# Attention tail queries of two heads in one score tile, and one order table per batch

## The edit

The 32 tail queries of both heads of a pair stand in one stationary operand of 64 columns, with zeros where a head's queries would meet the other head's keys. Its score tile has 64 rows and six matmuls, in place of two tiles of 32 rows and four matmuls each. The tile is turned once, in T0 of the even head, so a pair has 9 S units and 11 T units in place of 10 and 12; T0's copies now carry the columns of both heads. Four more copies of 64 partitions by 32 columns build the operand. The tail of the even head now lies ahead of its other columns, that of the odd head behind them. T1 to T5 wait for the head's four full tiles alone. The order of each engine is a literal table for a whole batch in place of the two patterns.

```diff
-ATTN_STAGES = {
-    "tensor": ("S0 p2 p3 E0 p4 S1 T0 T1 S2 T2 E1 Q T3 E2 S3 P0 T4 Y E3 S4 T5 E4 P1",
-               "S0 E0 p2 p3 Q p4 E1 T0 S1 T1 S2 T2 E2 S3 T3 P0 T4 Y S4 T5 E3 E4 P1"),
...
+ATTN_ORDER = {
+    "tensor": (
+        "S0.0 V0 V1 Q1.0 V2 S0.1 S0.2 V3 S0.3 S0.4 V4 S1.0 Q1.1 S1.1 T0.0 T0.1 S1.2 T0.2 S1.3 T0.3 S2.0 "
+        "T0.4 T0.5 P0.0 P0.1 S2.1 S2.2 P0.2 T1.1 P0.3 T1.2 P0.4 Q2.0 T1.3 Y0 P1.0 T1.4 S2.3 T1.5 S2.4 "
+        "P1.1 P1.2 Q2.1 P1.3 S3.0 P1.4 T2.0 T2.1 S3.1 T2.2 Y1 S3.2 T2.3 P2.0 S3.3 T2.4 P2.1 S4.0 T2.5 "
...
+        qd = sb("at_qd", [P, 2, 2, 2 * NT], F32R)
+        prob = sb("at_prob", [P, 2, NTILE - 1, N])
+        prob_t = sb("at_prob_t", [P, N])
...
+            tail = pt_h[NT:2 * NT] if low else pt_h[0:NT]
             if i == 0:
-                return [(dst[:, 0:4, NX:N], bank[:, 0:P].rearrange("p (t n) -> p t n", n=NT)),
-                        (tail[:, 4, NX:N], bank[0:NT, P:P + NT])]
-            return [(dst[:, i - 1, 0:NX] if i <= 4 else tail[:, 4, 0:NX], bank[0:TQ[i - 1], :])]
+                def ends(x):
+                    return x.rearrange("p t (c n) -> p t c n", n=NT)[:, :, 0:N // NT + 1:N // NT, :]
+                return [(ends(dst[:, 0:4, :]), bank[:, 0:8 * NT].rearrange("p (t c n) -> p t c n", c=2, n=NT)),
+                        (ends(tail[:, 4:5, :]), bank[0:NT, 8 * NT:10 * NT].rearrange("p (t c n) -> p t c n", c=2, n=NT))]
+            return [(dst[:, i - 1, NT:N] if i <= 4 else tail[:, 4, NT:N], bank[0:TQ[i - 1], :])]
...
                 for dst, src in ((q_s[a, p % 2, 0], qk_h[a, 0]), (q_s[z, p % 2, 0], q_l[a]),
-                                 (q_s[z, p % 2, 1], qk_h[z, 0]), (q_s[a, p % 2, 1], q_l[z])):
+                                 (q_s[z, p % 2, 1], qk_h[z, 0]), (q_s[a, p % 2, 1], q_l[z]),
+                                 (qd[a, p % 2, 0, 0:NT], qk_h[a, 0, NX:N]), (qd[a, p % 2, 1, 0:NT], q_l[a, NX:N]),
+                                 (qd[z, p % 2, 0, NT:], qk_h[z, 0, NX:N]), (qd[z, p % 2, 1, NT:], q_l[z, NX:N])):
...
+                            if i == NTILE - 1:
+                                terms = [(qd[:, par, 0, :], qk_h[:, 1, k]), (qd[:, par, 1, :], qk_h[:, 1, k]),
+                                         (qd[:, par, 0, :], k_l[:, k])]
+                                for j, (lhs, rhs) in enumerate(terms):
+                                    last = pe.matmul(slot[0:tq, a, 0:HALF], lhs, rhs, start=(j == 0), stop=(j == 2))
+                                continue
...
-                        exp_ok.wait(pe, b, (n + 1) * NTILE)
+                        exp_ok.wait(pe, b, s_count(n, 3 if i else 4))
...
-                                last = pe.transpose(bank[0:kw, t * NT:t * NT + P],
-                                                    prob[:, n % 2, 4, t * P:t * P + kw], ident[:, :])
+                                last = pe.transpose(bank[0:kw, 2 * t * NT:2 * t * NT + P],
+                                                    prob_t[:, t * P:t * P + kw], ident[:, :])
...
-                            q = slice(a * HALF, (a + 1) * HALF)
+                            q = slice(n % 2 * NT + a * HALF, n % 2 * NT + (a + 1) * HALF)
```

More of the change, by code:

```diff
@@ L29 @@
 NTILE = len(TQ)
+TS = [128, 128, 128, 128, 2 * NT]
 HALF = N // 2
@@ L403, in take_wait @@
     eng.sem_inc(taken, 1)
-ATTN_STAGES = {
[6 rows of a table removed]
+ATTN_ORDER = {
+    "tensor": (
[12 rows of a table added]
+    "scalar": (
[9 rows of a table added]
+    "vector": (
[9 rows of a table added]
 }
 def attn_order(engine):
+    names = {"Q": "QK", "P": "PV", "R": "TR"}
     steps = []
[L427 to L437, removed]
-    return steps
[L441 to L453, removed]
+    for token in ATTN_ORDER[engine].split():
+        name = token.rstrip("0123456789.")
+        steps.append((names.get(name, name), *(int(i) for i in token[len(name):].split("."))))
+    return steps
 def attn_phase(nc, sem, h, lead, wo_d):
@@ L482, in attn_phase @@
         v_s = sb("at_v_s", [P, NTILE, NH, 2 * HD], F32R)
-        prob = sb("at_prob", [P, 2, NTILE, N])
-        pt_h, pt_l = sb("at_pt_h", [P, NTILE, N], F32R), sb("at_pt_l", [P, NTILE - 1, N], F32R)
+        qd = sb("at_qd", [P, 2, 2, 2 * NT], F32R)
+        prob = sb("at_prob", [P, 2, NTILE - 1, N])
+        prob_t = sb("at_prob_t", [P, N])
+        pt_h, pt_l = sb("at_pt_h", [P, NTILE, N + NT], F32R), sb("at_pt_l", [P, NTILE - 1, N + NT], F32R)
         o_s = sb("at_o_s", [P, NTILE * P])
@@ L502, in attn_phase @@
         proj_h, proj_l = Tally(sem("at_proj_h"), NH), Tally(sem("at_proj_l"), NH)
[L503 to L506, removed]
+        stacked = [Tally(sem(f"at_stacked{i}"), NP // 2 * 224) for i in range(2)]
+        max_ok = Tally(sem("at_max_ok"), NP * 9)
+        exp_ok = Tally(sem("at_exp_ok"), NP * 9)
+        ptr_h, ptr_l = Tally(sem("at_ptr_h"), NP * 11), Tally(sem("at_ptr_l"), NP * 11)
         o_out = Tally(sem("at_o_out"), NH)
@@ L515, in stack_count, with s_count, t_count, tail_rows @@
         def stack_count(p):
-            return (p + 1) // 2 * 160
+            return (p + 1) // 2 * 224
+        def s_count(n, i):
+            return n // 2 * 9 + n % 2 * 5 + i + 1
+        def t_count(n, i):
+            return n // 2 * 11 + n % 2 * 5 + i + 1
+        def tail_rows(n):
+            return slice(n % 2 * NT, (n % 2 + 1) * NT)
         def pair_before(p):
@@ L558, in wait_slot_free @@
                 "QK": lambda: (proj_l, qk_index[unit] + 1),
-                "S": lambda: (exp_ok, unit[1] * NTILE + unit[2] + 1),
+                "S": lambda: (exp_ok, s_count(*unit[1:])),
                 "Y": lambda: (added, unit[1] + 1),
@@ L569, in wait_bank_free @@
             if unit[0] == "T":
-                ptr_l.wait(eng, b, unit[1] * 6 + unit[2] + 1 - (ptr_l.per if k < 2 else 0))
+                ptr_l.wait(eng, b, t_count(*unit[1:]) - (ptr_l.per if k < 2 else 0))
             else:
@@ L575, in _ @@
         def _(sp):
-            stacked[0].start(sp, 160)
+            stacked[0].start(sp, 224)
             stacked[1].start(sp)
@@ L610, in _ @@
             pool.wait_ge(zero_ok, 2)
+            pool.memset(qd[HD:P, :, :, 0:NT].bitcast(F32), 0.0).then_inc(zero_ok, 1)
+            pool.wait_ge(zero_ok, 3)
+            pool.memset(qd[0:HD, :, :, NT:].bitcast(F32), 0.0).then_inc(zero_ok, 1)
+            pool.wait_ge(zero_ok, 4)
             pool.memset(rowsum[:, :, :], 1.0).then_inc(zero_ok, 1)
             pool.memset(pt_h[:, NTILE - 1, :].bitcast(F32), 0.0).then_inc(zero_ok, 1)
-            pool.memset(prob[:, :, NTILE - 1, :], 0.0).then_inc(zero_ok, 1)
+            pool.memset(prob_t[:, :], 0.0).then_inc(zero_ok, 1)
             pool.memset(v_s[:, NTILE - 1, :, :].bitcast(F32), 0.0).then_inc(zero_ok, 1)
@@ L660, in run @@
                         n, i = step[1:]
-                        tq = TQ[i]
-                        max_ok.wait(act, b, n * NTILE + i + 1)
-                        act.activation(prob[0:tq, n % 2, i, :].rearrange("p (a n) -> p a n", a=2),
+                        tq = TS[i]
+                        dst = prob[:, n % 2, i, :] if i < NTILE - 1 else prob_t[0:tq, :]
+                        max_ok.wait(act, b, s_count(n, i))
+                        act.activation(dst.rearrange("p (a n) -> p a n", a=2),
                                        slot_view(slot_of[step], tq, HALF), ACT.Exp, bias=negmax[0:tq, n, i:i + 1],
@@ L688, in run @@
                                 bank_full.wait(act, b, bank_of[step] + 1)
-                                src = banks[bank_of[step] % 2][0:TQ[t], 0:D]
-                            last = act.activation(scaled[0:TQ[t], n % 2, t - 2, :], src, ACT.Copy,
-                                                  scale=rinv[0:TQ[t], n, t:t + 1])
+                                src = banks[bank_of[step] % 2][tail_rows(n), 0:D]
+                            scale = rinv[:, n, t:t + 1] if t < 4 else rinv[tail_rows(n), n - n % 2, t:t + 1]
+                            last = act.activation(scaled[0:TQ[t], n % 2, t - 2, :], src, ACT.Copy, scale=scale)
                             if t >= 3:
@@ L695, in _ @@
             run(PRO[2:], -1)
-            act.wait_ge(zero_ok, 7)
+            act.wait_ge(zero_ok, 9)
             with act.Fori(0, NB) as b:
@@ L751, in run @@
                         n, i = step[1:]
-                        ptr_h.wait(dve, b, n * 6 + i + 1)
+                        ptr_h.wait(dve, b, t_count(n, i))
                         for (dst, src), (high, _) in zip(transposed(True, bank_of[step], i),
@@ L756, in run @@
                         last.then_inc(ptr_l.sem, 1)
-                        if i == 0:
-                            exp_ok.wait(dve, b, (n + 1) * NTILE)
+                        if i == 1:
+                            exp_ok.wait(dve, b, s_count(n, 3 if n % 2 else 4))
                             dve.reciprocal(rinv[:, n, :], rowsum[:, n, :]).then_inc(rinv_ok.sem, 1)
@@ L773, in _ @@
             run(PRO[2:], -1)
-            dve.wait_ge(zero_ok, 7)
```

(12 more changed lines are left out.)

## The computation

```python
h = jnp.concatenate([_L0_tok_ref(x, freq_bands, W), txt], axis=1)   # (8, 544, 192)
h = h + _L0_attn_ref(_layernorm(h), w_qkv, w_o)
h = h + _L0_ffn_ref(_layernorm(h), phi, w1, b1, w2, b2)

def _L0_attn_ref(x, w_qkv, w_o):
    qkv = jnp.einsum('bpv,havn->bhapn', x, w_qkv)
    q, k, v = qkv[:, :, 0], qkv[:, :, 1], qkv[:, :, 2]
    attn = softmax(jnp.einsum('bhqn,bhkn->bhqk', q, k) / sqrt(64))
    out = jnp.einsum('bhqk,bhkn->bhqn', attn, v)
    return jnp.einsum('bpi,ij->bpj', out.transpose(0, 2, 1, 3).reshape(b, p, h * n), w_o)
```

## Baseline

| | |
|---|---|
| Median of 3 runs | 2595.48 us (2594.13 to 2596.64) |
| Profiled execution, its own time | 2593.96 us |
| Span of the profiled execution | 2592.2 us |
| PE busy over the span | 2411.2 us (93%) |
| DVE busy | 1803.4 us (70%) |
| ACT busy | 1491.3 us (58%) |
| Mean granted TensorE clock | 0.987 |

### One profiled run, no edit

The page is one execution under the profiler, slowest core; times in us unless marked ns, Lnnn a source line. Parts: engine busy times, 40 slices in busy tenths (PEclk is TensorE's granted clock), DMA queues, the critical chain, the costliest instruction groups (busy, mean ns, idle before and its releaser), DMA issues. The chain is left out here.

```text
span 2592.2 us, 50050 instructions
## 1 busy us (share of the span) xinstructions
PE 2411.2 (93%) x16168; PEld 2231.4 (86%) x16168; DVE 1803.4 (70%) x3339; ACT 1491.3 (58%) x3165; POOL 248.2 (10%) x368
## 2 busy tenths in 40 slices
PE   8999999998989899898998989989789999999999
PEld 8999999997878788888887888888667987898788
DVE  8988888876867778686786867868565345535543
ACT  4444444436767677676776767767554345435442
POOL 0000000010111201011111111111110001001100
PEclk9999999999999999999999999999899999999999
DMA  3000000102212122221212212222300000000000
GB/s 140 21 20 16 20 20 16 31 23 62 66 45 66 45 55 55 48 63 45 66 45 61 59 45 57 53 58 66 130 1 7 6 0 6 6 6 0 6 6 6
DMA packets 52335, 100.48 MB, mean 39 GB/s; under 512 B 9264, under 2 KB 13872, under 8 KB 50864
## 3 DMA queue, kind: packets, MB, share of 16 engines
q1 hardware_dynamic: 52144, 98.11, 14.8%
HBM read 26.49 MB, written 3.34 MB: 12 GB/s over the span
## 5 line engine op out<-in xcount | busy, mean ns | idle before, releaser
L321 PE MATMUL tok_acc<-tok_w,tok_feat 128*128 128x192 f32 x3456 | 565.4, 327 | 10.0 <-ACT tok_feat L258 10.0
L321 PEld LDWEIGHTS tok_acc<-tok_w,tok_feat 128*128 128x128 f32 x3456 | 563.7, 191 | 11.3 <-issue 10.3
L663 ACT ACTIVATE at_prob<-at_slot,at_negmax 128x544 f32<-128x544 f32 (+1 forms) x480 | 340.5, 709 | 150.3 <-DVE at_negmax L748 146.4
L748 DVE TENSOR_REDUCE at_negmax<-at_slot 128x1 f32<-128x544 f32 (+1 forms) x480 | 342.6, 714 | 104.7 <-PE at_slot L847 98.1
L670 ACT ACTIVATE at_pt_h<-at_bank 128x512 fp32r<-128x512 f32 (+3 forms) x672 | 317.0, 487 | 91.7 <-PE at_bank L868 77.4
L868 PE MATMUL at_bank<-ident,at_prob 128*128 128x128 f32 (+1 forms) x1920 | 292.8, 275 | 45.2 <-DVE at_pt_h L755 24.4
L755 DVE TENSOR_TENSOR at_pt_l<-at_bank,at_pt_h 128x512 fp32r<-128x512 f32 (+1 forms) x480 | 290.2, 605 | 51.7 <-ACT at_pt_h L670 44.4
L846 PE MATMUL at_slot<-at_k_s,at_q_s 128*128 128x272 f32 (+1 forms) x960 | 291.9, 323 | 25.2 <-issue 15.5
L868 PEld LDWEIGHTS at_bank<-ident,at_prob 128*128 128x128 f32 (+1 forms) x1920 | 208.1, 132 | 89.7 <-issue 80.7
L628 POOL TENSOR_TENSOR h<-at_scaled,h 128x192 f32 (+1 forms) x288 | 162.8, 593 | 1096.7 <-ACT at_scaled L690 1096.7
L847 PE MATMUL at_slot<-at_k_z,at_q_s 128*128 128x272 f32 (+1 forms) x960 | 260.6, 290 | 0.0
(11 more groups left out here) (179 smaller groups left out, 4628.6 us busy)
## 6 DMA issues: line engine op xcount, KB each, us to landing
at_k_s<-at_qk_h SPq DMA_DIRECT2D x196, 136.0 KB, 2.4
at_q_s<-at_qk_h SPq DMA_DIRECT2D x98, 136.0 KB, 2.4
at_q_s<-at_q_l SPq DMA_DIRECT2D x98, 136.0 KB, 2.4
at_k_z<-at_k_l SPq DMA_DIRECT2D x98, 136.0 KB, 2.4
tok_x<-in_x_dram SPq DMA_DIRECT2D x40, 256.0 KB, 2.6
tok_w<-in_w_tok_dram SPq DMA_DIRECT2D x4, 1152.0 KB, 9.6
out_dram<-h SPq DMA_DIRECT2D x8, 384.0 KB, 2.7
at_stage<-in_w_qkv_dram SPq DMA_DIRECT2D x2, 1152.0 KB, 11.0
```

What stands on the lines that cost most here:

```text
L321: last = pe.matmul(acc[t][:, 0:D], feat[:, s, kind, jj, t * P:(t + 1) * P], w[:, k, :], start=(k == 0), stop=(k == NKU - 1))
L663: act.activation(prob[0:tq, n % 2, i, :].rearrange("p (a n) -> p a n", a=2), slot_view(slot_of[step], tq, HALF), ACT.Exp, bias=negmax[0:tq ...
L748: dve.tensor_reduce(negmax[0:tq, n, i:i + 1], slot_view(slot_of[step], tq, HALF), AXXY, ALU.max, negate=True).then_inc(max_ok.sem, 1)
```

## Measured

Faster: a run takes 3.7% less time than it did.

The kernel takes 2498.82 us (median of 4 runs, 2498.13 to 2499.76), against 2594.81 us in the same comparison: a ratio of 0.963, 95% interval 0.9613 to 0.9646, or 96.0 us less. The profiled execution spans 2496.5 us.

What follows compares the result with a forecast made beforehand. The prediction took the ring PE, DVE, ACT, PE through two slots and two banks to set the attention's pace. Between the removed engine time (38 to some 50 us) and 90 us it took 65 us off: 2530 us, range 2480 to 2580.

Steps and rivals of the forecast that it cites:

- a term that was put at nothing: Attention: the new orders move everything else and T1 no longer waits for the tail tile; no gain counted.
- the removed engine time: Attention, per pair: about 0.8 us of PE, 1 us each of ACT and DVE; over 48 pairs 38 and some 50 us.
- one turn in fourteen of the slots and banks: Attention: slot uses fall from 14 to 13 per pair, bank uses likewise; if the ring alone set the pace, 90 us go.
- TensorE's 92% busy overstates its load: Attention: PE's 92% busy is overstated, because matmuls recorded at 0.29 us start 0.13 us apart; no engine is full.
- The way to slower that was feared: Before each pair's first score tile: four copies, 2.4 us exposed, add 115 us, about 2645 us; slower by over 0.2%: 0.09.

## Afterwards

### Why the prediction was right in its direction and low in its size

The time fell by 96.0 us where 65 us were forecast; 2498.8 us lies inside the range of 2480 to 2580 us. The main cause of the measured outcome is that one merged tail tile per pair of heads not only takes work away but also lets the odd head's probabilities be turned while the even head's last products with the values (its PV units) still run, and that the new orders make use of both. With the merged tile and the old order patterns the kernel took 2584.07 us, only 11.5 us less than before. With the whole change, but with 13 turning units per batch moved back behind those products, it took 2562.2 us: 61.7 us of the 96 were lost. That the range held is in part luck, since the larger part of the gain hangs on a term that was put at nothing.

- The forecast of 65 us stood between the removed engine time (38 us of TensorE, some 50 us each of DVE and ACT) and 90 us, one turn in fourteen of the slots and banks. The first bound was near: DVE's recorded time fell by 57.0 us, ACT's by 34.7 us. With TensorE's removed work put back as repetition that changes no value, 25.1 us came back, with that of DVE and ACT 29.9 us. Both were not put back in one run, so it is not shown that they add up to 55 us.
- That the removed work comes off the time in any order was not so. In the old patterns the same removal left 11.5 us: with two score slots and two transpose banks, the engines waited for one another instead (the exponentials 138.4 us for their maxima over 1120 us, against 123.6 us before).
- The step that failed is that the new orders move everything else and that no gain is counted for it. On the merged tile they brought 84.5 us, and with them the time passed even the bound of 90 us, which counts turns and keeps the waits of each turn as they were.
- What the diff showed and the prediction left unused: in the old kernel the unit T0, which turns an odd head's tail queries, writes tail columns that the products of the head before still read. T0 comes first there, so all turning of that head stood behind the last of those products. With the merged tile an odd head has no T0; turns and products alternate, and a bank is emptied while PE does something else. The old tiles under the new orders, with only T0 behind those products, took 2646.7 us, 51 us more than before: the orders and the early turning need the merged tile.
- That TensorE's 92% busy overstates its load was true to a smaller degree than the reason given for it suggests. Its 8121 matmuls share 1115.68 us, 0.137 us each, close to the 0.13 us between two starts that the prediction read: TensorE's overlapping records are not added up (at 0.29 us each they would make nearly twice the stretch). That two thirds of its removed work came back in time (25.1 of 38 us) fits an engine that is nearer to full.
- The way to slower that was feared, the four more copies per pair making the stacked operands late at a price of up to 115 us, did not come about: over 620 to 1740 us PE waited 1.5 us in all for the last of these transfers. With the four copies doubled the time rose by 28.7 us, so the risk was real.

The Trainium skill, Perfetto Trace Analysis, section Matmuls, says that independent groups of matmuls should rotate through different PSUM banks, so that emptying one overlaps the next group. The trace agrees as far as it goes: with the 13 units moved back, three turning units in a row on two banks made PE wait 1.07 us at one place and 34.8 us in all over 1120 us, against 2.4 us with other products between them. Both kernels rotate through two banks, and no run had more.

The parts do not add up to the whole (25.1, 29.9 and 61.7 us are more than 96 us), since each was taken from the finished kernel. What the orders bring beside the overlap was not split further, and no pattern made anew for the merged tile was tried.

### What to carry to other kernels

Where several engines hand tiles round through two buffers, removed work may turn into time only if the order is made again around it: here the same removal was worth 11.5 us in the old order and 96 us in the new one. Look in the diff for units that disappear, and ask which ordering constraint goes with them; here undoing what that allowed cost 61.7 us, more than putting back TensorE's work (25.1 us) or that of DVE and ACT (29.9 us). Between units that share a bank pair, put work that needs neither bank.

### What the runs showed of the hardware

A row maximum or an exponential over 544 columns takes the same time on few partitions as on many, which is why merging two tiles that fill 32 partitions each takes one of the two away. On 32 partitions they took 707 and 699 ns (kernel before), on 64 partitions 714 and 709 ns (kernel after, shown above), and on 128:

```profile
L778 DVE TENSOR_REDUCE at_negmax<-at_slot 128x1 f32<-128x544 f32 x384 | 274.0, 717 | 54.6 <-PE at_slot L883 50.8
L693 ACT ACTIVATE at_prob<-at_slot,at_negmax 128x544 f32<-128x544 f32 x384 | 272.6, 710 | 43.7 <-DVE at_negmax L778 41.5
```

Small copies saved little time here. DMA issues of the kernel after, 771 to 922 us (size, median us from issue to landing):

```profile
at_q_s<-at_q_l SPq DMA_DIRECT2D x14, 136.0 KB, 2.4
...
at_qd<-at_q_l SPq DMA_DIRECT2D x14, 8.0 KB, 1.8
```

A copy of 8 KB landed after 1.8 us, one of 136 KB after 2.4 us. With a second set of four small ones per pair on the same queue, the large ones behind them were late at 26 places, by up to 2.2 us.
